# The opening of a four-layer attention and expert network, worked by group of two tiles

## What was changed

The contexts and tokens come by two transfers each, those of group 1 behind three small weight loads. Context norm, turns, keys, values and the two evacuations of the turned contexts run per group, with banks and semaphores of their own. GpSimd makes the identity before the diagonal, and clears the value tiles and the routing tiles behind the powers of group 0. TensorE's twelve opening matmuls are pieces of their own, all three at the start. On TensorE the turns of group 1 stand before the first scores of A0.0, its keys and values behind them; on VectorE the norms of group 1 stand before the first softmax. The rest of the orders is as before.

```diff
 TENSOR_ORDER = """
-keysA0 A0.0 keysA0*2 A0.0*2 keysA2*2 prepare A0.0 keysA1 A0.0 keysA2 A0.0*2 keysA1 A0.0 keysA2*3 keysA3 frontF0.0
+opening*3 keysA0.0 A0.0 keysA0.0*2 A0.0 keysA0.1 A0.0 keysA0.1*2 keysA2*2 prepare A0.0 keysA1 A0.0 keysA2 A0.0*2
+keysA1 A0.0 keysA2*3 keysA3 frontF0.0 keysA2 frontF0.0 A0.1 keysA2 upF0.0*2 A0.1 keysA3*2 A0.1*2 frontF0.0 upF0.0*2
...
 SCALAR_ORDER = """
-gates keysA0 A0.0 keysA0 A0.0 gates keysA0*2 keysA2 prepare A0.0 keysA1 A0.0*3 keysA2 keysA1 keysA2*4 frontF0.0 keysA3
+gates keysA0.0 A0.0 keysA0.0 A0.0 gates keysA0.0*2 keysA0.1*4 keysA2 prepare A0.0 keysA1 A0.0*3 keysA2 keysA1 keysA2*4
...
 VECTOR_ORDER = """
-context normA0.0*3 context normA0.1 normA0.0 normA0.1 cleared normA0.1*2 spread*2 A0.0*4 rows A0.0*4 normF0.0*4 keysA3
+context.0 normA0.0*3 context.0 normA0.0 cleared spread*2 context.1 normA0.1*3 context.1 normA0.1 A0.0*4 rows A0.0*4
...
 POOL_ORDER = """
-diagonal constants*3 resets normA0.0 normA0.1 spreadA0.0.0 spreadA0.0.1 spreadA0.1.0 spreadA0.1.1 normA0.0 normF0.0
+constants diagonal context.0 normA0.0 constants resets spreadA0.0.0 spreadA0.0.1 context.1 normA0.1 spreadA0.1.0
...
-    load(K.ctx[:, :, :], "ctx", K.ctx_loaded)
-    load(K.X[:, :, :], "x", K.x_loaded)
+    def load_rows(g):
+
+        sp.dma_start(K.ctx[:, own(g), :], A["ctx"][:, own(g), :]).then_inc(K.ctx_loaded[g], 16)
+        sp.dma_start(K.X[:, own(g), :], A["x"][:, own(g), :]).then_inc(K.x_loaded[g], 16)
+
+    load_rows(0)
     load(K.w_first_c[0:DC, :], "w_first_c", K.first_c_loaded)
     load(K.cols[:, :], "columns", K.columns_loaded)
     load(K.w_first[:, :], "w_first", K.first_loaded)
+    load_rows(1)
     load(K.cT[A1][0:DC, :], "ctxT", K.ctxT_loaded)
     load(K.w_c[0:DC, :], "w_c", K.w_c_loaded)
...
+def first_context_tensor(nc, pe, K, g):
+
+    yield
+    pe.wait_ge(K.ctxn_ready, g + 1)
+    for i, t in enumerate(tiles(g)):
+        last = nc.tensor.transpose(K.bank[TURN_FIRST[g]][0:DC, i * P:(i + 1) * P], K.ctxn[:, t, :], K.ident[:, :])
+    last.then_inc(K.cT_psum, 1)
+    yield
+    pe.wait_ge(K.first_c_loaded, 16)
+    pe.wait_ge(K.cT_ready, g + 1)
+    if g:
+        pe.wait_ge(K.v_ready, 1)
+    nc.tensor.matmul(K.bank[K_FIRST[g]][:, 0:GC], K.w[A0]["k"], K.cT[A0][:, g * GC:(g + 1) * GC], start=True, stop=True)\
+        .then_inc(K.k_psum, 1)
+    yield
+    if g:
+        pe.wait_ge(K.k_ready, 1)
+    context_values(nc, K, A0, K.bank[V_FIRST[g]], tiles(g)).then_inc(K.v_psum, 1)
+
+
+def first_context_scalar(nc, act, K, g):
+
+    cols, z = slice(g * GC, (g + 1) * GC), K.bank[TURN_FIRST[g]][0:DC, 0:GC]
+    yield
+    act.wait_ge(K.columns_loaded, 16)
+    act.wait_ge(K.cT_psum, g + 1)
+    act.activation(K.cT[A0][:, cols], z, ACT.Identity, scale=K.col["tln_g"][0:DC], bias=K.col["tln_b"][0:DC])\
+        .then_inc(K.cT_ready, 1)
+    yield
+    act.wait_ge(K.k_psum, g + 1)
+    act.activation(K.kT[A0][:, own(g), :, :].rearrange("p t y k -> p (t y k)"), K.bank[K_FIRST[g]][:, 0:GC], ACT.Identity,
+                   bias=K.col["k_b"]).then_inc(K.k_ready, 1)
+    yield
+    act.wait_ge(K.v_psum, g + 1)
     act.wait_ge(K.ones_set, 1)
     for h in range(2):
...
+    last.then_inc(K.v_ready, 1)
+    yield
+    act.activation(K.cT[A3][:, cols], z, ACT.Identity, scale=K.col["ln_x_g"][0:DC], bias=K.col["ln_x_b"][0:DC])\
+        .then_inc(K.cT3_ready, 1)
...
+    if p == A0:
+        pe.wait_ge(K.v_ready, g + 1)
+    elif g == 0:
+        pe.wait_ge(K.v_ready, 3)
     weighted(0)
...
         if j == 0:
             pe.wait_ge(K.ctxT_loaded, 16)
             pe.wait_ge(K.w_c_loaded, 16)
-            pe.wait_ge(K.k_ready, 1)
+            pe.wait_ge(K.v_ready, 2)
         elif j == 1:
-            pe.wait_ge(K.v_ready, 1)
+            pe.wait_ge(K.k_ready, 2)
...
@@ l3_prepare_tensor @@
     pe.wait_ge(K.const_steps, 3)
     pe.wait_ge(K.columns_loaded, 16)
+    pe.wait_ge(K.cT_ready, GROUPS)
+    pe.wait_ge(K.cT3_ready, GROUPS)
...
+def context_pool(nc, pool, K, g):
+
+    yield
+    pool.wait_ge(K.ctx_steps, (g + 1) * (2 * TG + 1))
+    power(nc, pool, K, K.crstd[:, 1, own(g)], K.crstd[:, 0, own(g)], K.ctx_factors)
...
+def context_normed_vector(nc, dve, K, g):
+
+    steps = Once(K.ctx_steps, g * (2 * TG + 1))
+    yield
+    dve.wait_ge(K.ctx_loaded[g], 16)
+    for t in tiles(g):
         dve.bn_stats(K.cstats[:, t, :], K.ctx[:, t, :]).then_inc(steps.sem, steps.one())
...
+    yield
+    dve.wait_ge(K.ctx_factors, g + 1)
+    for t in tiles(g):
         last = dve.tensor_scalar(K.ctxn[:, t, :], K.ctx[:, t, :], K.cmv[:, t, 0:1], K.crstd[:, 1, t:t + 1],
                                  ALU.subtract, ALU.mult)
     last.then_inc(K.ctxn_ready, 1)
```

More of the change, by code:

```diff
@@ L77 @@
-F3.0*2 A3.1 F3.0 A3.1*2 F3.0 A3.1*4 F3.0 A3.1 F3.0 F3.1 F3.0 F3.1*4 upF3.1*8 downF3.1*8
+opening*3 keysA0.0 A0.0 keysA0.0*2 A0.0 keysA0.1 A0.0 keysA0.1*2 keysA2*2 prepare A0.0 keysA1 A0.0 keysA2 A0.0*2
+keysA1 A0.0 keysA2*3 keysA3 frontF0.0 keysA2 frontF0.0 A0.1 keysA2 upF0.0*2 A0.1 keysA3*2 A0.1*2 frontF0.0 upF0.0*2
+downF0.0 upF0.0 A0.1 upF0.0*2 A0.1 upF0.0 A0.1 upF0.0*2 A0.1 upF0.0 downF0.0 upF0.0*2 downF0.0 upF0.0*2 frontF0.1
+downF0.0*2 frontF0.1 downF0.0 upF0.0 downF0.0*3 upF0.0 downF0.0*2 upF0.1 downF0.0 upF0.1 downF0.0*5 upF0.1 frontF0.1
@@ new lines @@
+upF0.1*3 A1.0 downF0.1 A1.0 upF0.1 A1.0 upF0.1*3 A1.0 upF0.1 A1.0 downF0.1*3 A1.0 downF0.1 A1.0 upF0.1 A1.0 upF0.1
+A1.0*2 upF0.1 A1.0 upF0.1 A1.0 upF0.1 downF0.1*2 upF0.1 downF0.1*2 frontF1.0 downF0.1*2 frontF1.0 downF0.1 upF1.0
+downF0.1*5 upF1.0*2 frontF1.0 upF1.0*2 A1.1 upF1.0 A1.1 upF1.0*2 A1.1*2 downF1.0 upF1.0 downF1.0 upF1.0*2 A1.1
+downF1.0*3 A1.1 downF1.0 A1.1 upF1.0 A1.1 upF1.0 A1.1*2 upF1.0 A1.1 downF1.0*2 A1.1 upF1.0 downF1.0 upF1.0 downF1.0
+upF1.0*2 frontF1.1 downF1.0*2 frontF1.1 downF1.0*2 upF1.1 downF1.0*4 upF1.1*2 frontF1.1 upF1.1*2 A2.0 upF1.1 A2.0*2
@@ new lines @@
+upF1.1 downF1.1 A2.0*2 upF1.1*2 downF1.1 A2.0 upF1.1 downF1.1 upF1.1 A2.0*2 upF1.1 A2.0*2 downF1.1 upF1.1 A2.0*2
+upF1.1 A2.0 upF1.1 downF1.1*3 upF1.1 downF1.1 frontF2.0 upF1.1 frontF2.0 downF1.1 upF1.1 downF1.1*9 upF2.0 frontF2.0*2
+upF2.0*2 A2.1 downF2.0 A2.1*2 upF2.0 frontF2.0 A2.1*2 frontF2.0 upF2.0*2 A2.1 downF2.0 frontF2.0 downF2.0 A2.1*2
+upF2.0 A2.1*2 upF2.0 A2.1*2 upF2.0 A2.1 downF2.0*3 prepare downF2.0*3 frontF2.1 prepare frontF2.1 prepare A3.0 upF2.1
+A3.0 frontF2.1 A3.0 frontF2.1 upF2.1 downF2.1 upF2.1 frontF2.1 upF2.1 A3.0 downF2.1 A3.0*2 frontF2.1 upF2.1 A3.0
@@ L78 @@
+upF2.1 A3.0*2 frontF2.1 upF2.1 A3.0*2 F3.0 downF2.1 A3.0*2 upF2.1 A3.0 upF2.1 downF2.1*6 F3.0*3 warming*2 F3.0 A3.1
+warming*2 A3.1*2 F3.0*4 A3.1 F3.0 A3.1*2 F3.0*2 A3.1 F3.0 A3.1*2 F3.0 A3.1*4 F3.0 A3.1 F3.0 F3.1 F3.0 F3.1*4 upF3.1*8
+downF3.1*8
 """
 SCALAR_ORDER = """
-gates keysA0 A0.0 keysA0 A0.0 gates keysA0*2 keysA2 prepare A0.0 keysA1 A0.0*3 keysA2 keysA1 keysA2*4 frontF0.0 keysA3
-frontF0.0 A0.1 keysA2*2 gateF0.0*2 A0.1 keysA3*2 gateF0.0 A0.1 gateF0.0*2 A0.1*2 gateF0.0*3 A0.1 gateF0.0*7
@@ L83 @@
[L83 to L87, removed]
@@ L88 @@
-frontF2.1 gateF2.1 A3.0*2 frontF2.1 gateF2.1*2 A3.0*4 gateF2.1 A3.0 frontF2.1 gateF2.1 A3.0 frontF2.1 gateF2.1 A3.0*2
-gateF2.1*2 F3.0 A3.1*3 F3.0*2 A3.1*2 F3.0*3 A3.1*2 F3.0*3 A3.1*3 F3.0*3 A3.1*3 F3.0*2 F3.1*3 unitsF3.1*10
+gates keysA0.0 A0.0 keysA0.0 A0.0 gates keysA0.0*2 keysA0.1*4 keysA2 prepare A0.0 keysA1 A0.0*3 keysA2 keysA1 keysA2*4
+frontF0.0 keysA3 frontF0.0 A0.1 keysA2*2 gateF0.0*2 A0.1 keysA3*2 gateF0.0 A0.1 gateF0.0*2 A0.1*2 gateF0.0*3 A0.1
+gateF0.0*7 frontF0.1*2 gateF0.0*2 gateF0.1*4 A1.0 gateF0.1*2 A1.0 gateF0.1*4 A1.0 gateF0.1 A1.0*4 gateF0.1*3 A1.0
@@ new lines @@
+gateF0.1*3 frontF1.0*2 gateF1.0*4 A1.1 gateF1.0 A1.1 gateF1.0*4 A1.1*2 gateF1.0*2 A1.1*3 gateF1.0*2 A1.1 gateF1.0*5
+frontF1.1*2 gateF1.1*4 A2.0 gateF1.1*2 A2.0*2 gateF1.1*2 A2.0*3 gateF1.1*3 A2.0*2 gateF1.1*2 A2.0 gateF1.1*2 frontF2.0
+gateF1.1*2 frontF2.0 gateF1.1 gateF2.0 frontF2.0*2 A2.1 gateF2.0*2 A2.1*2 gateF2.0 frontF2.0*2 A2.1 gateF2.0 A2.1*2
+gateF2.0 frontF2.0 A2.1*2 gateF2.0*2 A2.1 gateF2.0 prepare frontF2.1 prepare frontF2.1 A3.0 prepare frontF2.1 gateF2.1
+A3.0*2 frontF2.1 gateF2.1 A3.0*2 frontF2.1 gateF2.1*2 A3.0*4 gateF2.1 A3.0 frontF2.1 gateF2.1 A3.0 frontF2.1 gateF2.1
@@ L90 @@
+A3.0*2 gateF2.1*2 F3.0 A3.1*3 F3.0*2 A3.1*2 F3.0*3 A3.1*2 F3.0*3 A3.1*3 F3.0*3 A3.1*3 F3.0*2 F3.1*3 unitsF3.1*10
 """
 VECTOR_ORDER = """
-context normA0.0*3 context normA0.1 normA0.0 normA0.1 cleared normA0.1*2 spread*2 A0.0*4 rows A0.0*4 normF0.0*4 keysA3
-frontF0.0*4 keysA3 frontF0.0 gateF0.0 frontF0.0 gateF0.0 frontF0.0 gateF0.0 frontF0.0 A0.1 frontF0.0 A0.1 gateF0.0*2
-A0.1 gateF0.0*4 A0.1 gateF0.0 A0.1 gateF0.0*7 A0.1 gateF0.0*2 A0.1*2 gateF0.0 normF0.1 gateF0.0 normF0.1 gateF0.0
-normF0.1 gateF0.0*2 normF0.1 gateF0.0*4 frontF0.1 gateF0.0 frontF0.1*3 gateF0.0 frontF0.1 gateF0.0*2 frontF0.1*2
@@ L97 @@
-gateF0.0 gateF0.1 gateF0.0 gateF0.1*2 frontF0.1 gateF0.1 gateF0.0 normA1.0*2 gateF0.1 normA1.0 frontF0.1 gateF0.1
```

(123 more changed lines are left out.)

16 lines of the change are left out of this document (6 added, 10 removed).

## What the kernel has to compute

```
x = x + tanh(g_xattn[0]) * L0_xattn(layernorm(x), ctx)   # 16 heads of 8, 64 queries, 64 keys
    ctxn = layernorm(ctx) * tln_g + tln_b                # 96 wide; the last layer has its own gain and bias
    k, v = ctxn @ k_w + k_b, ctxn @ v_w + v_b
    q    = (layernorm(layernorm(x)) * ln_g + ln_b) @ q_w + q_b
    out  = softmax(q k^T / sqrt(8)) v
x = x + tanh(g_ffn[0]) * L0_ffn(layernorm(x))            # 32 experts, top 6, one shared
...                                                      # three more layers of the same kind
```

## Baseline

| | |
|---|---|
| time, median of the runs | 248.65 us (lowest 248.27) |
| profiled execution, its own time | 248.6 us |
| its span on the slowest core | 246.8 us (eight cores: 244.9 to 246.8) |
| granted TensorE clock of the cores, mean | 0.994 to 1.0 of full speed |
| busy: PE, VectorE, ScalarE, GpSimd | 230.8, 188.7, 108.1, 109.2 us |
| PE busy in the first eight of 40 slices, tenths | 5 8 9 9 9 9 8 9 |
| DMA busy in the same slices, tenths | 6 9 9 8 8 4 4 6 |
| chain that ended last, by engine | PE 80%, VectorE 5%, DMA 4%, ScalarE 4%, GpSimd 4% |

### Its profile

The page is one execution under the profiler, slowest core; times in us unless marked ns, Lnnn a source line. Parts: engine busy times, 40 slices in busy tenths (PEclk is TensorE's granted clock), DMA queues, the critical chain, the costliest instruction groups (busy, mean ns, idle before and its releaser), DMA issues.

```text
span 246.8 us, 5542 instructions; the slowest of 8 cores (244.9 to 246.8 us)
## 1 busy us (share of the span) xinstructions
PE 230.8 (94%) x1985; PEld 189.8 (77%) x1985; DVE 188.7 (76%) x675; ACT 108.1 (44%) x251; POOL 109.2 (44%) x161
## 2 busy tenths in 40 slices
...
DMA packets 6851, 20.05 MB, mean 81 GB/s; under 512 B 1700, under 2 KB 2664, under 8 KB 6440
## 3 DMA queue, kind: packets, MB, share of 16 engines
...
## 4 chain that ended last, share of the span: by engine, by line
PE 80%; DVE 5%; DMA 4%; ACT 4%; POOL 4%; issue 2%; SPq 0%; POOLq 0%; DVEq 0%; ACTq 0%
PE ps L1735 16%; PE ps L1714 13%; PE ps L1715 13%; DMA work<-c_scratch 3%; PE ps L756 3%; PE ps L932 3%; PE ps L915 2%; PE ps L923 2%; POOL work L1818 2%; PE ps L809 2%; PE ps L1185 2%; PE ps L1144 2%; PE ps L2138 2%; PE ps L2194 1%; DMA c_scratch<-cw_rows 1%
## 5 line engine op out<-in xcount | busy, mean ns | idle before, releaser
L1818 POOL TENSOR_TENSOR work<-work 128x256 f32<-128x256 f32 x64 | 45.5, 729 | 50.3 <-DMA work<-c_scratch 26.6
L1782 ACT ACTIVATE work<-ps 128x256 f32<-128x256 f32 x88 | 33.0, 383 | 55.7 <-PE ps L1715 55.6
L1735 PE MATMUL ps<-raw,work 128*128 128x128 f32 x352 | 47.3, 277 | 0.6 <-POOL work L1818 0.6
L1831 DVE SCALAR_TENSOR_TENSOR work<-work,ps 128x256 f32<-128x256 f32 x88 | 36.4, 415 | 14.1 <-ACT work L1782 13.7
L1735 PEld LDWEIGHTS ps<-raw,work 128*128 128x128 f32 x352 | 44.4, 192 | 3.0 <-POOL work L1818 1.0
L1714 PE MATMUL ps<-yT_expert,raw 128*128 128x256 f32 x144 | 43.9, 387 | 0.3 <-DVE work L1838 0.3
L1715 PE MATMUL ps<-yT_expert,raw 128*128 128x256 f32 x144 | 42.8, 379 | 0.0
L1838 DVE SCALAR_TENSOR_TENSOR work<-work,ps 128x256 f32<-128x256 f32 x88 | 36.6, 417 | 2.1
L1715 PEld LDWEIGHTS ps<-yT_expert,raw 128*128 128x128 f32 x144 | 27.4, 190 | 3.7
L1714 PEld LDWEIGHTS ps<-yT_expert,raw 128*128 128x128 f32 x144 | 23.3, 190 | 4.2 <-DVE work L1838 2.1
L688 POOL TENSOR_TENSOR raw<-raw,minus_half 128x2 f32<-128x2 f32 (+3 forms) x11 | 8.8, 798 | 27.0 <-DVE raw L720 15.4
...
## 6 DMA issues: line engine op xcount, KB each, us to landing
...
raw<-in_experts SPq DMA_DIRECT2D x4, 768.0 KB, 10.9
...
raw<-in_experts_down SPq DMA_DIRECT2D x1, 512.0 KB, 10.8
```

What stands on the lines that cost most here:

```text
L1735: last = nc.tensor.matmul(d_bank[:, i * P:(i + 1) * P], prod[:, i * P:(i + 1) * P], weight(K, p, j, 2), start=j == 0 and i == 0, stop=j == ...
L1782: act.activation(V.th[n % 3], K.bank[up_bank(p, g, j)][:, 0:GC], ACT.Tanh, scale=0.5).then_inc(K.th_ready.sem, 1)
L1818: pool.tensor_tensor(prod, prod, V.c[:, r, :], ALU.mult).then_inc(K.hid_made.sem, 1)
L1831: dve.scalar_tensor_tensor(out=V.gate[n % 2], in0=V.th[n % 3], scalar=1.0, in1=bank[:, 0:GC], op0=ALU.add, op1=ALU.mult).then_inc(K.gate_m ...
```

## Timing with the edit

New time over old: 1.0431, so slower.

The changed kernel took 259.06 us (median; 258.41 to 259.19), the kernel before 248.27 us on the same chip: ratio 1.0431, 95% interval 1.0412 to 1.0451. It is slower by 10.8 us. One of the five executions of the kernel before took 287.74 us, in a slower state of the chip, and the ratio leaves it out. The prediction had 250.9 us, range 248.8 to 253.0.

A forecast was written before the change was run, and what follows sets the result against it. TensorE, held by a serial opening chain until about 12.5 us and then busy 94% in fixed order, was taken as the bound: 248.65 plus 2.5 for later second scores, less 0.2, gives 250.9 us, range 248.8 to 253.0.

The forecast's parts named there:

- The start of the stream moves the end nearly one for one: TensorE's fixed-order stream, PE busy 94% of the span behind the opening chain: a shift of its start shifts the end about equally.
- The opening matmuls, which held the first turn until 7.45 us, start 1.2 us earlier: TensorE's opening matmuls, which held the first context turn until 7.45 us, were to start about 1.2 us earlier.
- Keys near 8.3 us, spreads ending near 10.9: First group: keys near 8.3 us and not 10.8, VectorE's two key spreads (2.14 us) ending near 10.9.
- Second group turned near 13.2 us, first scores at 13.3: Second group's contexts, turned before the first scores, ready about 13.2 us; scores(0) near 13.3 us and not 12.50.
- Second scores at 18.1, 2.5 us late: scores(1), behind the second group's keys and values and two later key matmuls: near 18.1 us and not 15.54.
- The gap is TensorE idle, worth its own length: TensorE's added wait of 2.5 us before scores(1) adds that length to the time; little behind it can take it up.
- The way to the other side: If ScalarE's waits overlap better and the second group's chain ends by 14.5 us, the 1.2 us saved survives: 247.5 us.

## Review

### Why the prediction was too small by 8 us

The change made the kernel slower by 10.8 us (259.06 against 248.27). The largest single part of it that the runs isolated was TensorE's clock. With the second group's context turns ahead of the first scores, TensorE stood still for 3.86 us, and behind that pause its granted clock was 0.50: from 14.4 to 17.7 us on the cores with spans of 251 us, for up to 14 us (15 to 29) on the slowest, 256.5 us. With 16 matmuls whose result nothing reads put into the pause and nothing else changed, the time was 254.55 us, 4.5 us less. In the kernel before, a pause of 3.5 us made by extra VectorE work gave 255.27 us, and 251.81 with the pause filled: a wait that costs 3.75 us above 248.06 at full clock costs 7.2. Nearly as large as the clock's part is what is left without it and without a second cost, GpSimd's clearing beside VectorE's norm (2.1 us): 4.4 us, for which the opening in two halves leaves TensorE without work.

Step by step:

- **The start of the stream moves the end nearly one for one.** Held. A core 5.9 us late at its first expert turn ended 6.2 us late; another was 11.3 and 11.6.
- **The opening matmuls, which held the first turn until 7.45 us, start 1.2 us earlier.** The start held, 1.65 against 2.75 us, and it bought little. On the core whose rows the forecast read, the first turn had begun at 7.29 us, 0.06 behind the end of the context norm, so there was next to nothing to win; on other cores it was up to 1.1 us. In the changed kernel these matmuls took 5.49 us on the five faster cores and held the turn until 6.93 us, though the contexts were normed at about 5.2.
- **Keys near 8.3 us, spreads ending near 10.9.** Missed. The keys were there at 9.55 us on the faster cores and 10.69 on the slowest, the spreads ended at 11.7 and 12.9. The forecast took the first token norm at its length before (0.6 us), but the change had put GpSimd's 2.02 us clearing beside it, and it took 2.38. With the clearing alone moved back ahead of the diagonal the norm took 0.60 us again and the kernel 256.94 us, 2.1 us less. That cost fell on the slower cores, most of all on the slowest, whose tokens had also landed some 1.4 us late and whose first token turn waited 2.31 us. On the five faster cores the opening matmuls held the keys: the key matmul began at 8.35 to 8.40 us, and with the clearing moved it began at 8.29 to 8.37 on the cores where they ran for 5.49 us. On a core where they took 4.47 us, with the clearing moved and the pause filled, the keys were there at 8.49 us and the spreads ended at 10.67.
- **Second group turned near 13.2 us, first scores at 13.3.** The mechanism held, the times were 14.14 and 14.60 us on a faster core. With the clearing moved and the pause filled they were 13.09 and 13.44 on a core with short opening matmuls.
- **Second scores at 18.1, 2.5 us late.** Measured 21.37 us (5.8 late) on a faster core and 24.95 on the slowest. With both costs away 18.97 us, 3.4 late. So the serial path alone was mis-sized by 0.9 us: key matmul, values, their evacuation (0.81 us) and two key matmuls of a later attention (1.95 us) stand in a row between the scores. The first exponential was late by as much, 21.65 us on a faster core against 16.12 before.
- **The gap is TensorE idle, worth its own length.** This is the step that failed. The forecast itself had TensorE without work from its query projection to past 13 us and priced that as waiting only. Half the clock behind it nearly doubled what followed: the first scores took 1.98 or 1.99 us on seven cores (1.90 on one) and not 1.09. What the forecast had at nothing was worth 4.5 us when taken away alone, and 4.2 when the clearing had been moved first.
- **The way to the other side** (the second group's chain ends by 14.5 us, 247.5) did not come about: even with both costs away the second group's values were evacuated at 16.8 us, as the forecast had it (near 17).

With both costs taken away the kernel took 252.71 us, against the forecast's 250.9. The median lies inside its range, two of the four executions (253.51 and 254.84) do not. The 10.8 us are then about 4.5 for the clock, 2 for the clearing beside the norm and 4.4 left, of which the trace shows 3.4 already at the first expert turn. The parts are differences of medians, to about 1 us: in some executions the tokens of some cores landed up to 1.7 us late, and that is in them. In the two executions in which no core was held up (251.81 and 251.90 us) 3.6 us are left.

The 4.4 us that are left were first put down to the order alone. That fell: with the first group's scores ahead of the second group, and the clearing and the pause dealt with as well, they started at 10.36 and 11.77 us, and a core with its full clock still had a span of 249.0 us, against 248.4 to 249.8 with the second group ahead and 244.9 to 246.8 before. What is shown is only that the opening in two halves left TensorE short of work: its first expert turn came at 31.6 and 31.4 us in these two kernels and at 28.0 before, with about 24 us of matmuls ahead of it in each (the filling left out) and 7.7, 7.4 and 4.3 us without work. That a better order of the same halves would get it back was not shown, and nor was the reverse.

On the clock, the Trainium skill, "TensorE: Matmul & The Clock Gate", section "What's actually happening", has TensorE's clock halved when idle and restored by sustained work. The traces agree in direction: 0.50 behind a pause of 3.9 us, 1.00 with it filled on the cores whose tokens came in time, and back to 1.00 while the stream ran. That work brings it back soon they do not show, and here the measurement decides: on the slowest core TensorE was busy for 12.72 of the 14 us at 0.51, and with the first group's scores ahead one core stayed at 0.50 for 20 us with TensorE busy throughout. On the norm, the Trainium skill, "SBUF — State Buffer", section "Who interferes with whom", has VectorE's tensor_scalar among the operations that can take a pair of ports shared with GpSimd, and one engine then blocked for the other's whole instruction. The trace agrees: the clearing began at 5.38 us and took 2.02, the norm began at 5.46 and took 2.38, and it takes 0.60 without the clearing.
